# One write per bf16 part instead of one per term, in an attention and mixture-of-experts kernel

### Which function is being tuned?

```python
q = (x @ Wq).reshape(B, T, 2 * H, HD)      # B, T, H, HD = 8, 512, 16, 4
k = (x @ Wk).reshape(B, T, 2 * KVH, HD)    # KVH = 8
q, k = apply_rope(q, cos, sin), apply_rope(k, cos, sin)
q1, q2, k1, k2 = ...                       # two score maps per head
attn1 = causal_attn(q1, k1, vcat, scale)
attn2 = causal_attn(q2, k2, vcat, scale)
attn = attn1 - lambda_full * attn2
...                                        # RMS norm, @ Wo
x = _layernorm(x + attn)
x = _layernorm(x + ffn(x))                 # top-1 of 8 experts
```

### What was edited?

The six terms are put in another order, so that the terms which use one part lie at a constant stride. Each part is then written to all its terms by one transfer, whose source repeats the part along a broadcast axis. Part 0 goes to three terms, part 1 to two, part 2 to one. `STORED` counts three transfers instead of six. The first batch's dense writes of k, which ScalarE issues, use the same helper.

```diff
-Q_PART = [0, 0, 0, 1, 1, 2]
-K_PART = [0, 1, 2, 0, 1, 0]
+Q_PART = [0, 0, 0, 1, 2, 1]
+K_PART = [1, 2, 0, 0, 0, 1]
...
-        TERMS_OF = [sorted(enumerate(parts_of), key=lambda of: of[1]) for parts_of in (Q_PART, K_PART)]
+        TERMS_OF = [[slice(0, 3), slice(3, 6, 2), slice(4, 5)], [slice(2, 5), slice(0, 6, 5), slice(1, 2)]]
         PART_DONE = [1, 3, 4]
...
+        def write_part(eng, bn, a, part, terms):
+            dst = qk_parts[bn, a, terms].rearrange("m g r d k t -> (g r d k) m t")
+            eng.dma_start(dst, over(parts[:, a, part, :], [P, dst.shape[1], T], 1)).then_inc(s_written[a], 16)
+
         def write_parts(eng, bn, a):
 
-            for term, part in TERMS_OF[a]:
+            for part, terms in enumerate(TERMS_OF[a]):
                 wait(eng, s_split[a], 4 * bn + PART_DONE[part])
-                eng.dma_start(qk_parts[bn, a, term].rearrange("g r d k t -> (g r d k) t"),
-                              parts[:, a, part, :]).then_inc(s_written[a], 16)
+                write_part(eng, bn, a, part, terms)
 
         def write_apart(eng, bn, a):
 
-            for term, part in TERMS_OF[a]:
+            for part, terms in enumerate(TERMS_OF[a]):
                 wait(eng, s_apart[a], 2 * part + 2 if bn == 0 else 2 * bn + 6)
-                eng.dma_start(qk_apart[bn, a, term].rearrange("g r d k t -> (g r d k) t"),
-                              apart[:, a, part, :, :, :].rearrange("p n j l -> p (n j l)"))\
+                dst = qk_apart[bn, a, terms].rearrange("m g r d k t -> (g r d k) m t")
+                eng.dma_start(dst, over(apart[:, a, part, :, :, :].rearrange("p n j l -> p (n j l)"),
+                                        [P, dst.shape[1], 2 * T], 1))\
                     .then_inc(s_gapped if bn and a == 0 else s_stored[a], 16)
...
-        STORED = 16 * TERMS
+        STORED = 16 * 3
...
-            for term, of in TERMS_OF[1]:
-                if term == 1:
+            for of, terms in enumerate(TERMS_OF[1]):
+                if of == 1:
                     part(1, 1)
                 wait(act, s_split[1], PART_DONE[of])
-                act.dma_start(qk_parts[0, 1, term].rearrange("g r d k t -> (g r d k) t"), parts[:, 1, of, :])\
-                    .then_inc(s_written[1], 16)
+                write_part(act, 0, 1, of, terms)
```

### What did one profiled run look like?

How to read it: one execution, slowest core, us unless ns; L and a number is a source line. 1 busy time by engine, 2 the same in 40 slices (tenths; PEclk the granted TensorE clock), 3 DMA queues, 4 the chain that set the end, 5 groups by cost and what they waited for, 6 DMA issues and landing times.

```text
span 666.5 us, 19081 instructions
## 1 busy us (share of the span) xinstructions
PE 583.1 (87%) x6905; PEld 320.3 (48%) x6905; DVE 532.6 (80%) x1302; ACT 426.8 (64%) x896; POOL 405.8 (61%) x604
## 2 busy tenths in 40 slices
PE   3299998999999999999999999999986987899872
PEld 0134443434444443444454344444432786799862
DVE  6487987998997899899889979989954688466642
ACT  1103887888877787887878788787885334244421
POOL 6236237575677686866767687632546066577873
PEclk9655999999999999999999999999999899799987
DMA  3767556563656655465665546653307643465560
GB/s 112 244 214 245 161 185 196 172 200 109 220 164 195 215 171 191 117 216 161 208 216 168 188 140 195 186 160 102 101 24 238 208 128 106 165 192 188 188 216 16
DMA packets 69557, 113.65 MB, mean 171 GB/s; under 512 B 19916, under 2 KB 42060, under 8 KB 69180
## 3 DMA queue, kind: packets, MB, share of 16 engines
q1 hardware_dynamic: 57256, 75.75, 37.4%
q0 software_dynamic: 8944, 33.79, 14.7%
q10 hardware_dynamic: 3264, 2.89, 1.3%
HBM read 69.18 MB, written 46.82 MB: 174 GB/s over the span
## 4 chain that ended last, share of the span: by engine, by line
PE 51%; DVE 25%; DMA 9%; issue 7%; ACT 3%; POOL 2%; SPq 2%; POOLq 0%; ACTq 0%; DVEq 0%
DVE mr L1441 15%; PE bank L758 11%; PE bank L886 10%; DMA rows<-qk_parts 5%; PE bank L899 4%; PE bank L688 4%; PE bank L670 4%; PE bank L679 3%; PE bank L766 2%; PE bank L795 2%; PE bank L706 2%; PE bank L715 2%; ACT work L957 2%; PE bank L769 2%; DMA xr<-x_sorted 1%
## 5 line engine op out<-in xcount | busy, mean ns | idle before, releaser
L1441 DVE TENSOR_REDUCE mr<-bank 128x8 f32<-128x512 f32 x576 | 369.2, 682 | 49.9 <-PE bank L688 29.4
L957 ACT ACTIVATE work<-bank 128x512 f32<-128x512 f32 x576 | 313.4, 601 | 73.1 <-PE bank L715 50.0
L758 PE MATMUL bank<-work,v_aug 128*32 128x512 f32 (+7 forms) x2048 | 170.5, 417 | 0.0
L688 PE MATMUL bank<-rows 64*128 64x384 bf16 (+7 forms) x512 | 145.1, 295 | 0.0
L679 PE MATMUL bank<-rows 64*128 64x128 bf16 (+7 forms) x512 | 141.8, 295 | 0.0
L715 PE MATMUL bank<-qd,kz 64*128 64x384 bf16 (+7 forms) x512 | 136.9, 285 | 0.0
L706 PE MATMUL bank<-qd,kz 64*128 64x128 bf16 (+7 forms) x512 | 133.4, 285 | 0.0
L670 PE MATMUL bank<-bits 64*128 64x128 bf16 x448 | 100.9, 227 | 9.5 <-DVE mr L1441 8.4
L670 PEld LDWEIGHTS bank<-bits 64*128 64x128 bf16 x448 | 41.8, 94 | 122.0 <-DVE mr L1441 106.3
L697 PE MATMUL bank<-bits 64*128 64x128 bf16 x448 | 97.2, 223 | 0.0
L886 PE MATMUL bank<-xr,rows 128*128 128x256 f32 (+1 forms) x368 | 79.2, 373 | 10.3 <-issue 7.5
(11 more groups left out here) (202 smaller groups left out, 1002.3 us busy)
## 6 DMA issues: line engine op xcount, KB each, us to landing
qk_apart<-apart SPq DMA_DIRECT2D x54, 256.0 KB, 3.5
rows<-qk_apart SPq DMA_DIRECT2D x64, 192.0 KB
kz<-qk_apart SPq DMA_DIRECT2D x64, 192.0 KB
qk_parts<-parts SPq DMA_DIRECT2D x90, 128.0 KB, 2.9
qk_apart<-apart POOLq DMA_DIRECT2D x42, 256.0 KB, 3.8
rows<-qk_parts SPq DMA_DIRECT2D x64, 96.0 KB
qd<-qk_parts SPq DMA_DIRECT2D x64, 96.0 KB
x_sorted<-in_c_pad SPq DMA_DIRECT2D x9, 390.0 KB, 7.1
```

Source lines behind the costliest of these rows:

```text
L688: pe.matmul(bk[:, wa:T], qz[lo:lo + L, kv, i - 1].rearrange("p j l -> p (j l)"), kd[lo:lo + L, kv, 0:T - wa], start=False, stop=True, skip ...
L758: m = pe.matmul(pv_b[32 * t:32 * t + 32, L * kb:T], v_aug[:, vb, kv + v, kb, :], cols, start=kb == 0, stop=True, skip_group_check=True)
L957: nc.scalar.activation(prob[:, pos, r, :], st_b[no % ST_RING][:, :], ACT.Exp, scale=HD ** -0.5).then_inc(s_sfree, 1)
L1441: V.tensor_reduce(mr[:, s % 2, u % 2, i, i:i + NB], nat_b[no % NAT_RING][:, :].rearrange("p (n t) -> p n t", t=L), AX.X, ALU.max)\
```

### How fast was the old version?

| | before |
|---|---|
| median of 3 runs | 667.61 us |
| profiled execution | 668.24 us |
| its span | 666.5 us |
| TensorE (PE) busy | 583.1 us, 87% |
| VectorE (DVE) busy | 532.6 us, 80% |
| ScalarE (ACT) busy | 426.8 us, 64% |
| GpSimd (POOL) busy | 405.8 us, 61% |
| sync queue's DMA (q1) | 75.75 MB, 37.4% of 16 engines |
| chain that ended last | PE 51%, DVE 25%, DMA 9% |

### What did the forecast say?

The prediction had TensorE busy 87% of the span, its first matmul of a pair waiting 30.2 us for dense rows. From 667.6 us it took 2.3 us for later phases and 0.3 us at the start: 665.0 us, range 659.5 to 669.5.

### What happened to the run time?

The edit cost 1.1% of the run time.

The kernel after the change takes 673.51 us, median of 21 runs (670.48 to 682.92), and the kernel before, run beside it, 667.41 us (661.16 to 672.31). The ratio is 1.011, 95% interval [1.0085, 1.0136]: slower by 1.1%; the medians differ by 6.1 us. The prediction was 665.0 us in 659.5 to 669.5.

The account below looks back on a forecast made before the run.

Parts of the forecast that it names:

- The sync queue is freed, and little of it is on the path: Sync queue: about 1 to 2 us freed a block, little on the path, as it waited 62.4 us for turned maxima.
- a merged issue at 0.77 us: Sync queue: a merged issue might cost as much as a load of two strides, 0.77 us.
- a block of six writes at 2.3 us: Sync queue: a block of six writes, some 3 to 4.3 us before, becomes 2.3 us.
- 17.7 us over 20 later waits: TensorE's first matmul of a pair: waits for dense rows after the first pair, 0.9 us each.
- The 0.9 us a phase that went into the sum: TensorE's wait for dense rows: eight phases at 0.9 us set a ceiling of 7 us on the gain.
- 2.3 us of gain: Phases where a write block can stand before the awaited loads: a third of the 7 us ceiling is gained.
- 0.3 us was counted: Kernel start: gain of 0.3 us, while the last single-term write's 4.46 us and the loads behind it stay.
- And of GpSimd's 42 half. Bytes and pieces stay: GpSimd's writes: about half of 42 issues go, while every row of 1 or 2 KB is still written to every term.
- The slower way that was named: Sync queue: a merged three-term write fills its ring and delays loads, 3.06 us in seven batches, 689 us; slower by over 1%: 0.10.
- The row it leaned on: Sync queue, at 109.33 us: a load took 5.96 us instead of 2.90 us, cited for the ring filling up.

### Why was the prediction wrong?

A phase here is the work on one pair of key heads, from TensorE's first matmul of the pair to that of the next; in seven of the phases GpSimd writes the next batch's q. The kernel became slower by 1.1% because of one part of the change, the merged set-apart writes of q that GpSimd issues, 21 transfers instead of 42. With these alone put back to one transfer a term the kernel took 664.5 us where the kernel before took 667.8 us; with these alone merged it took 672.2 us.

- **The sync queue is freed, and little of it is on the path: right.** The prediction took a merged issue at 0.77 us and a block of six writes at 2.3 us. With the merged writes an issue's median on the sync queue is 0.55 us (dense) and 0.52 us (set apart), and the block that had taken 4.30 us took 2.20 us. The queue's waits for the turned maxima rose from 62.4 to 92.1 us: it gained slack that it had already had. Its "17.7 us over 20 later waits" counted the weight load and the matmul behind it as two waits: by the weight load it was 10.3 us in 11 phases. The 0.9 us a phase that went into the sum stays the same by that count. At the end of the phases without GpSimd's writes these waits fell from 7.5 to 4.4 us, where 2.3 us of gain had been forecast. At the start 0.3 us was counted, and the first pair's first matmul came 0.76 us sooner (29.61 us for 30.37 us); but the kernel with GpSimd's writes alone merged, whose first writes are as before, had it at 29.83 us, so most of that may be scatter. The gain of 2.6 us that was forecast, start included, fits the 3.3 us by which the median of the kernel with GpSimd's writes put back is under that of the kernel before; the interval of that ratio, 0.9933 to 1.0009, does not exclude no gain at all.
- **"And of GpSimd's 42 half. Bytes and pieces stay": this step failed.** It counted GpSimd's issues as a saving and the bytes as neutral, and no term stood for when the bytes come. GpSimd issued its six times 256 KB in 3.30 us before and in 2.17 us after, from 8.4 us into the phase on; the sync queue's loads for the next pair are issued until 9.9 us and share the same 16 DMA engines. From 10.5 to 12.5 us of one such phase GpSimd's queue had 70.4% of the engines and the sync queue 25.8% before, and 99.1% against 3.0% after; the mean of the sync queue over the seven such phases fell from 22.5% to 8.9%. The seven phases lengthened by 5.65 us in sum, and TensorE's waits for the dense rows at their end rose from 2.8 to 8.8 us. With the three merged writes spread by small clears between them, so that they took 3.85 us to issue, these waits were 3.4 us and the kernel took 665.4 us, under the 667.8 us of the kernel before (ratio 0.9945, 0.9908 to 0.9982). The slow six-issue sequence had been a throttle.
- **The slower way that was named was the right kind on the wrong queue.** It had the sync queue's own ring fill up, with 3.06 us a batch and 689 us. That queue's merged writes cost nothing: with them merged and GpSimd's single the time was 664.5 us. The row it leaned on, a load of 5.96 us at 109.33 us of the trace before, fell in a phase in which GpSimd was writing; in that stretch GpSimd's queue had 71.5% of the engines and the sync queue 18.9%, which tells what the load met.
- **The clock was not in the sum.** In the profiled execution after the change TensorE's granted clock fell to half, 1.2 GHz, for 3.41 us in three phases, each after a wait of 1.87 to 2.85 us for the rows, and these three phases were 1.58, 1.41 and 1.52 us longer than before the change. That is most of the 5.19 us by which the phases behind the writes grew. It follows from the waits but not from each of them: the kernel before waited 2.08 us at the same place before phase 6 without a fall, and the kernel with GpSimd's writes alone merged waited 2.43 us there and had no fall in any of those phases.

That the loads starve because of the meeting is shown from the other side too: delaying GpSimd's writes to 11.8 us of the phase took the loss out of the write phases (99.63 us for the seven, 107.47 us after the change, and no wait for the rows at their end), although the delay cost time in other phases and the kernel took 669.2 us. Why the engines hardly serve the loads while close writes of GpSimd are queued stays open, as does what made other phases longer when the writes were delayed.

### What carries over to other kernels?

When issues are merged, ask when the same bytes now arrive and what else wants the DMA engines then: an issue sequence that is slow can be what leaves room for a load on the path. Read each queue's share of the engines in the microseconds in which the awaited load is under way, and merge the writes of a queue only where it does not meet such a load. Here all merged writes but GpSimd's could have stayed (664.5 us), or all of them with pauses between GpSimd's (665.4 us).

### What did the runs show of the hardware?

- Two queues did not share the 16 engines evenly. In one microsecond of phase 21 after the change GpSimd's queue moved 98 packets and the sync queue 4, with its loads issued 2 us earlier and not yet landed; with a pause between GpSimd's writes it was 75 and 59. Such a microsecond stands in the trace before too (108 and 16, from 11 us into phase 21); after the change it is the second such in a row in that phase (96 and 18 just before). The Trainium skill, page "DMA: Bandwidth & Descriptors", section "Queues, rings and completion order", says that each DMA engine round-robins between the queue rows it has work for, packet by packet. If every engine then had a packet of the loads at hand, the loads would by that rule alone have had about every second packet; the trace with 98 to 4 does not agree with that, and the measurement decides. The trace does not tell the engines apart, so whether each had one at hand is not shown.
- GpSimd's issue of a merged write grows little with its size: 0.57, 0.76 and 0.84 us for 256, 512 and 768 KB in one phase, where three separate writes of 256 KB cost three times 0.54 us.
- A wait of TensorE can cost more than itself: after the change three waits of 1.87, 2.24 and 2.85 us were each followed by 3.41 us at half the clock, in phases 1.4 to 1.6 us longer than before. Waits of 2.08 and 2.43 us in other traces were not.
